# A convolution, attention and mixture-of-experts kernel: VectorE's steps in another order, experts among the short jobs, ranks in 16 bits

### What is the reference?

```python
x = x + conv3x3(group_norm(x, groups=32), weight) + bias          # NCHW, 128 -> 128 channels
t = to_tokens(x)                                                  # (32, 1024, 128)
u = layer_norm(t)
q = z_ring(u.reshape(heads=16, d=8) + rx_theta)                   # products of cosines: queries, keys, values
a = softmax(q @ q.T / sqrt(8)) @ q                                # per image and head, 1024 x 1024
x1 = layer_norm(u + a @ w_comb.T + b_comb) * g1 + beta1
h = relu((cos(x1[..., :8]) * cos(ry_theta)) @ w1.T + b1)          # 512 hidden
t = t + layer_norm(x1 + h @ w2.T + b2) * g2 + beta2
v = layer_norm(t)
p = softmax(v @ router_w + router_b); top two of 8 experts, their weights renormalised
t = t + sum of (v @ expert_w[e] + expert_b[e]) * p[e] over the two
return from_tokens(t)
```

### Which lines change?

VectorE's steps get other slots: the normalised and padded image is made in slots 1 to 3 of the next step instead of slots 58 to 60, the second half of the tokens is normalised in slot 4 of the next step, the group moments are cut in two, the divisions of the sums move later, and the first passes of the cosines go from slots 62 and 1 to 6 into slots 12 to 16. Two experts go to slots 43 and 44, ahead of the turn of the gates, and the two bias jobs stand between experts. GpSimd makes the angles in the next step, behind the features. The comparisons that rank the experts are stored as bfloat16, with a copy of their table of earlier experts. The load of the image waits for the same job as before, but is no longer tied to the "pre" stage alone.

```diff
     jobs += [(38, "finish", "route", 0, 0)]
     jobs += [(39 + i, "conv", "tokens", i, 0) for i in range(2)]
     jobs += [(41 + i, "keys", "key", i, 0) for i in range(2)]
-    jobs += [(43, "finish", "turn_gates", 0, 0)]
-    jobs += [(44 + i, "finish", "expert_bias", i, 0) for i in range(2)]
+    jobs += [(45, "finish", "turn_gates", 0, 0)]
+    jobs += [(47 + 2 * i, "finish", "expert_bias", i, 0) for i in range(2)]
     jobs += [(at, "finish", "expert", n // 2, n % 2)
-             for n, at in enumerate((46, 47, 48, 49, 52, 53, 54, 55, 56, 57, 58, 59, 61, 62, 63))]
+             for n, at in enumerate((43, 44, 46, 48, 52, 53, 54, 55, 56, 57, 58, 59, 61, 62, 63))]
     jobs += [(50 + n, "attend", "combine", 0, n) for n in range(2)]
     jobs += [(60, "finish", "image", 0, 0)]
...
         logits = sb("logits", [128, BLOCKS, EXPERTS])
         top = sb("top", [128, BLOCKS])
         below = sb("below", [128, BLOCKS, EXPERTS])
-        ahead_of = sb("ahead_of", [128, BLOCKS, EXPERTS, EXPERTS])
-        tied = sb("tied", [128, BLOCKS, EXPERTS, EXPERTS])
+        ahead_of = sb("ahead_of", [128, BLOCKS, EXPERTS, EXPERTS], BF16)
+        tied = sb("tied", [128, BLOCKS, EXPERTS, EXPERTS], BF16)
         rank = sb("rank", [128, BLOCKS, EXPERTS])
         weight = sb("weight", [128, BLOCKS, EXPERTS])
...
@@ -406,11 +407,9 @@
                         wait(sp, scores_ready, step * PAIRS)
                     sp.wait_ge(spill_done[1], 16 * MOVES * step + 16 * MOVES)
                     move_keys(1)
-                if "pre" in stages:
-                    if "conv" in stages:
-                        sp.wait_ge(job_taken, base + where["conv", 1, 6] + 1)
-                    else:
-                        wait(sp, job_taken, base)
+                if "conv" in stages and ("pre" in stages or "attend" not in stages):
+                    sp.wait_ge(job_taken, base + where["conv", 1, 6] + 1)
                     sp.dma_start(image[:], x[step + OFFSET["pre"], :, :]).then_inc(image_loaded, 16)
                 if "keys" in stages:
                     at = step + OFFSET["keys"]
...
@@ -681,7 +680,9 @@
             def mix(base, where, blk):
 
 
-                pool.wait_ge(job_taken, base + (where["expert", blk, 1] + 1))
+                behind = [("expert", blk, 1)] + ([("expert_bias", blk // 4, 0)] if blk < BLOCKS - 1 else [])
+                pool.wait_ge(job_taken, base + (max(where[which] for which in behind) + 1))
                 pair = gated[:, blk % 2, :, :]
                 link(nc.gpsimd.tensor_tensor(pair[:, 0, :], pair[:, 0, :], pair[:, 1, :], ALU.add))
...
                     if "finish" in stages:
 
                         pool.wait_ge(feature_ready, finish + 1)
+                    make_angle(keyed, keyed_phase, 0)
+                    make_angle(keyed, keyed_phase, 1)
                     bias_residuals(keyed, keyed_phase, 0)
                     bias_residuals(keyed, keyed_phase, 1)
                 if "finish" in stages:
@@ -738,22 +740,17 @@
                     mix(base, where, 1)
                 if "conv" in stages:
                     layer_rstd(0, conv, 1)
+                if "finish" in stages:
+                    mix(base, where, 2)
+                    mix(base, where, 3)
+                if "attend" in stages:
+                    layer_rstd(1, step, 0)
                 if "pre" in stages:
                     pool.wait_ge(group_stats_ready, pre + 1)
                     link(nc.gpsimd.tensor_tensor(group_rstd[:, 0:1], group_stats[:, 1, 0:1], eps[:, 0:1], ALU.add))
                     nc.gpsimd.tensor_tensor(group_rstd[:, 1:2], group_rstd[:, 0:1], minus_half[:, 0:1],
                                             ALU.pow).then_inc(group_rstd_ready, 1)
                 if "finish" in stages:
-                    mix(base, where, 2)
-                if "conv" in stages:
-                    make_angle(conv, conv_phase, 0)
-                if "finish" in stages:
-                    mix(base, where, 3)
-                if "conv" in stages:
-                    make_angle(conv, conv_phase, 1)
-                if "attend" in stages:
-                    layer_rstd(1, step, 0)
-                if "finish" in stages:
                     for blk in range(4, 7):
                         mix(base, where, blk)
...
@@ -812,27 +809,30 @@
                     link(nc.vector.bn_stats(pixel_stats[:, 1, :], image[:, HALF:TOKENS]))
                     link(nc.vector.bn_aggr(channel_stats[:], pixel_stats[:].rearrange("p a s -> p (a s)")))
 
-            def group_moments():
-
-
+            def group_moments(part):
+                means, spreads = (turned_stats[:, n, :].rearrange("p (g c) -> p g c", c=GROUP_CHANNELS) for n in range(2))
+                if part == 1:
+                    link(nc.vector.tensor_tensor(deviation[:], deviation[:], deviation[:], ALU.mult))
+                    link(nc.vector.tensor_tensor(deviation[:], deviation[:], spreads, ALU.add))
...
+                    return
                 link(nc.vector.tensor_copy(spread_stats[:], channel_stats[:].unsqueeze(2).broadcast_to([C, 2, 32])))
                 link(nc.vector.transpose(turned_stats[:].rearrange("p v c -> p (v c)"),
                                          spread_stats[:].rearrange("p v c -> p (v c)")))
-                means, spreads = (turned_stats[:, n, :].rearrange("p (g c) -> p g c", c=GROUP_CHANNELS) for n in range(2))
...
@@ -857,10 +857,10 @@
                 if ends_half:
                     last.then_inc(stats_ready[layer], 1)
 
-            def normalise(layer, at, half, source, target):
+            def normalise(layer, at, half, source, target, quarters=range(4)):
 
                 dve.wait_ge(rstd_ready[layer], 2 * at + (half + 1))
-                for blk in range(4 * half, 4 * half + 4):
+                for blk in range(4 * half + quarters.start, 4 * half + quarters.stop):
                     last = nc.vector.tensor_scalar(target[:, blk, :], source[:, blk, :], token_stats[:, layer, blk, 0:1],
                                                    rstd[:, layer, blk:blk + 1], ALU.subtract, ALU.mult)
...
@@ -960,7 +960,7 @@
                     link(nc.vector.tensor_tensor(tied[:], other, own, ALU.is_equal))
                 elif part == 1:
                     nc.vector.tensor_tensor(ahead_of[:], other, own, ALU.is_gt)
-                    link(nc.vector.tensor_tensor(tied[:], tied[:], is_earlier[:].unsqueeze(1).broadcast_to(all_pairs),
+                    link(nc.vector.tensor_tensor(tied[:], tied[:], is_earlier16[:].unsqueeze(1).broadcast_to(all_pairs),
                                                  ALU.mult))
                 else:
...
@@ -985,8 +984,9 @@
                 nc.vector.scalar_tensor_tensor(gate_parts[:, :, 1, :], by_half, DATA_SCALE, gate_parts[:, :, 0, :],
                                                ALU.mult, ALU.subtract).then_inc(gate_parts_ready, 1)
 
-            def unscale_gates():
-
+            def unscale_gates(at):
+                dve.wait_ge(gates_ready, at + 1)
                 link(nc.vector.tensor_scalar(gates_unscaled[:], gates[:], unscale[:, 1:2], None, ALU.mult))
 
...
                     if "attend" in stages:
                         if group == 12:
                             place_values(1, step, 0)
-                        if group == 42:
+                        if group == 48:
                             divide_sums(step, 0)
-                        if group == 43:
+                        if group == 49:
+                            divide_sums(step, 2)
+                        if group == 50:
+                            turn_context(0)
+                        if group in (53, 54):
+                            if group == 53:
+                                made("combine", 0, 1)
+                            token_moments(1, attended, range(2 * group - 106, 2 * group - 104), group == 54)
+                        if group == 57:
                             divide_sums(step, 1)
-                        if group == 48:
-                            divide_sums(step, 2)
-                        if group == 49:
-                            turn_context(0)
-                        if group in (52, 53):
-                            if group == 52:
-                                made("combine", 0, 1)
-                            token_moments(1, attended, range(2 * group - 104, 2 * group - 102), group == 53)
-                        if group == 61:
-                            normalise(1, step, 0, attended, normed1).then_inc(normed1_ready, 1)
+                        if group == 59:
+                            normalise(1, step, 0, attended, normed1, range(0, 2))
+                        if group == 60:
+                            normalise(1, step, 0, attended, normed1, range(2, 4)).then_inc(normed1_ready, 1)
                     if "finish" in stages:
                         if group == 0:
...
@@ -1153,7 +1155,7 @@
                         if group == 37:
```

(64 more changed lines are left out.)

### Where does the old version spend its time?

The page is one execution under the profiler, slowest core; times in us unless marked ns, Lnnn a source line. Parts: engine busy times, 40 slices in busy tenths (PEclk is TensorE's granted clock), DMA queues, the critical chain, the costliest instruction groups (busy, mean ns, idle before and its releaser), DMA issues.

```text
span 4497.7 us, 89727 instructions
## 1 busy us (share of the span) xinstructions
PE 4128.3 (92%) x32580; PEld 1307.7 (29%) x32580; DVE 3407.3 (76%) x7788; ACT 3899.4 (87%) x4129; POOL 1888.1 (42%) x2058
## 2 busy tenths in 40 slices
PE   1899999999999999999999999999999999999994
PEld 0222233333223333223332222332223333223222
DVE  6368787778877777888777787777787777787655
ACT  0799999989989989899999989998899999999990
POOL 1124443344443344443345444345444345454324
PEclk7999999999999999999999999999999999999996
DMA  2011111101111101111101111101111101111100
GB/s 58 20 38 48 43 39 48 39 29 43 48 34 48 45 24 43 48 34 48 46 22 43 48 34 48 47 22 42 48 34 48 48 29 35 48 40 37 43 15 10
DMA packets 82297, 176.00 MB, mean 39 GB/s; under 512 B 6288, under 2 KB 7640, under 8 KB 81856
## 3 DMA queue, kind: packets, MB, share of 16 engines
q1 hardware_dynamic: 79568, 169.24, 11.6%
q10 hardware_dynamic: 2288, 0.92, 0.1%
HBM read 86.18 MB, written 83.89 MB: 38 GB/s over the span
## 4 chain that ended last, share of the span: by engine, by line
PE 60%; DVE 19%; ACT 12%; issue 6%; POOL 1%; DMA 1%; SPq 0%; DVEq 0%; ACTq 0%; POOLq 0%
PE sums_acc L476 26%; ACT probs L636 12%; PE scores L456 9%; PE bank L503 8%; PE bank L567 7%; PE bank L551 6%; DVE normed_of L864 3%; DVE hidden L1083 2%; DVE normed L864 1%; PE bank L517 1%; DVE turned L1062 1%; DVE tokens_of L1060 1%; PE bank L529 1%; DVE normed L997 1%; DVE context L1018 1%
## 5 line engine op out<-in xcount | busy, mean ns | idle before, releaser
L636 ACT ACTIVATE probs<-scores 128x1024 f32<-128x1024 f32 x4096 | 3897.7, 1035 | 483.5 <-PE scores L456 432.9
L476 PE MATMUL sums_acc<-probs,values 128*32 128x512 f32 x16384 | 2102.5, 604 | 1.0 <-DVE sums L1009 0.7
L456 PE MATMUL scores<-queries,keys 32*128 32x512 f16 x8192 | 809.6, 385 | 61.5 <-ACT probs L636 41.1
L686 POOL TENSOR_TENSOR hidden<-hidden 128x512 f32<-128x512 f32 x256 | 353.9, 1382 | 1039.4 <-DVE hidden L1083 1039.4
L476 PEld LDWEIGHTS sums_acc<-probs,values 128*32 128x32 f32 x16384 | 365.2, 108 | 625.6 <-issue 553.7
L661 POOL TENSOR_TENSOR variance<-token_stats,eps 128x4 f32<-128x4 f32 x256 | 103.0, 403 | 1055.1 <-DVE token_stats L856 1055.1
L567 PE MATMUL bank<-w_expert,normed 128*128 128x512 f16 x1500 | 414.1, 385 | 105.3 <-DVE hidden L1083 64.6
L456 PEld LDWEIGHTS scores<-queries,keys 32*128 32x128 f16 x8192 | 206.0, 91 | 934.7 <-ACT probs L636 591.6
L1083 DVE TENSOR_TENSOR hidden<-bank,gates_unscaled 128x512 f32<-128x512 f32 x500 | 343.2, 686 | 163.4 <-PE bank L567 148.8
L503 PE MATMUL bank<-padded,w_conv 128*128 128x512 f16 x1674 | 417.2, 389 | 50.0 <-DVE padded L847 50.0
L864 DVE TENSOR_SCALAR normed<-attended,token_stats,rstd 128x128 f32<-128x128 f32 x512 | 200.0, 453 | 120.9 <-POOL rstd L663 120.9
(11 more groups left out here) (208 smaller groups left out, 4100.9 us busy)
## 6 DMA issues: line engine op xcount, KB each, us to landing
key_rows<-turned SPq DMA_DIRECT2D x128, 256.0 KB
query_rows<-turned SPq DMA_DIRECT2D x128, 256.0 KB
keys<-key_rows SPq DMA_DIRECT2D x128, 256.0 KB
queries<-query_rows SPq DMA_DIRECT2D x128, 256.0 KB
image<-in_x SPq DMA_DIRECT2D x32, 512.0 KB, 3.6
out_image<-image_out SPq DMA_DIRECT2D x32, 512.0 KB, 3.0
sums<-in_conv_w SPq DMA_DIRECT2D x1, 576.0 KB, 5.3
probs<-in_expert_w SPq DMA_DIRECT2D x1, 512.0 KB, 7.7
```

The costliest lines, as they stand in the source:

```text
L456: last = nc.tensor.matmul(scores[pair % 3][:, head % 2 * HALF:(head % 2 + 1) * HALF], keys[rows, quad, 128 * blk:128 * (blk + 1)], queries ...
L476: last = nc.tensor.matmul(sums_acc[STRIP * head:STRIP * (head + 1), :], values[:, blk, 8 * (quad // 2) + 2 * head + quad % 2, :], probs[:, ...
L636: nc.scalar.activation(probs[:, at % RING, :], scores[at % 3][:, :], ACT.Exp, scale=SCORE_SCALE).then_inc(probs_ready, 1)
L686: link(nc.gpsimd.tensor_tensor(pair[:, 0, :], pair[:, 0, :], pair[:, 1, :], ALU.add))
```

### How long did it take before?

| what | before |
|---|---|
| median of three runs | 4516.88 us (4497.1 to 4516.94) |
| profiled execution, its own time | 4499.47 us |
| its span in the trace | 4497.7 us |
| PE (TensorE matmul) busy | 4128.3 us, 92% |
| ACT (ScalarE) busy | 3899.4 us, 87% |
| DVE (VectorE) busy | 3407.3 us, 76% |
| POOL (GpSimd) busy | 1888.1 us, 42% |
| chain that ended last, by engine | PE 60%, DVE 19%, ACT 12%, issue 6% |
| granted TensorE clock | 0.98 of full speed in the mean |

### What happened to the run time?

New time over old: 0.986, so faster.

| | before | changed |
|---|---|---|
| median | 4516.91 us (4 runs) | 4448.84 us (4 runs, 4445.17 to 4453.59) |
| profiled execution, its own time | 4499.47 us | 4453.59 us |
| its span in the trace | 4497.7 us | 4451.8 us |
| ratio to before | | 0.986, 95% interval 0.9832 to 0.9889 |

The kernel is 68 us faster in the medians and 45.9 us in the two profiled executions. The profiled execution of before lies 17 us under its median; why, no trace shows.

A forecast was written before the change was run, and what follows sets the result against it. TensorE works 127.95 us of a 133.60 us steady step; 4.53 us of stalls less 0.3, 0.5, 0.8, 1.0 and 0.3, plus 0.4, gives 2.0 to 2.5 us, times some 31 steps: from 4516.88 to 4440 us, range 4375 to 4505.

The forecast's parts named there:

- The stalls of the experts and the gates, slots 42 to 63: TensorE's steady-step waits on VectorE, 4.53 us: gates' 0.91 gone, moments' 1.84 down to perhaps 0.3, normalisations' 1.78 to perhaps 0.5.
- four stalls of TensorE: Per step: 1.84 us behind group moments and late combine, 0.80 normalising tokens, 0.98 normalising attended tokens, 0.91 at the gates' turn.
- slots 55 to 57: These now hold group moments, a division and the placed values, which should stop TensorE for about 0.8 us.
- mixing long and short jobs: In the steady step, the even mix of long and short jobs may add 0.4 us of gain.
- The padded image: Made at slots 1 to 3, its 1.22 us last pass follows the moments, so the convolution waits 1.0 us.
- the cosine passes ahead of the take at slot 12: Cosine passes ahead of the take at slot 12 may cost another 0.3 us a step.
- Ranks in 16 bits: They shorten VectorE's gate chain; counted inside the first term, with no size of their own in the prediction.
- the first term: At the turn of the gates, their chain gets an expert or two to hide behind: 0.91 us a step gone.

### Why the time came out near the forecast, and which steps of it failed

The forecast was 4440 us, all of it from the steady step: 2.0 to 2.5 us in each of 31 steps. The kernel took 4448.84 us, but the step is only 0.42 us shorter in the profiled executions, and 0.8 us in two more traces of the same steady steps. Even if all that the medians gained beyond the ends (68 us less 38) lay in the 31 images after the first, it would be about 1.0 us a step, an estimate and half of what was forecast. The near hit is luck: the gain in the step was set too high, and the gain at the start and the end, about 38 us in the traces, was left out.

**Main cause.** Two things made the kernel faster. One is VectorE's and the jobs' new order: with the early load of the image taken back, the rest of the change ran in 4473.11 us against 4515.0 before, 41.9 us. In the traces 33 us of it show: 7.9 in the first image, 5.2 before the first and after the last exponential, and about 20 in the other images. The other is the early load: taken back it costs 24.3 us, done alone in the kernel before it brings 21.5 us. Before, the second image's load stood in SyncE's list behind the key moves of the first and was issued at 92.75 us instead of 42.12 us, and TensorE stood 35.33 us for that image instead of 9.14 us.

**The stalls of the experts and the gates, slots 42 to 63: right.** The forecast took four stalls of TensorE, 4.53 us a step, and left 0.8 of them (0.3 and 0.5), with 0.8 us new for slots 55 to 57 and 0.4 us back from mixing long and short jobs. All four are gone, a single new wait of 0.72 us stands there, behind the group moments alone, and by the exponentials' starts slots 42 to 63 and 0 to 3 are 4.70 us shorter. That is more than the 3.3 us forecast. The mechanism was right and the remainders were set too high.

**The padded image: right.** 1.0 us of waiting of the convolution was forecast, because the last pass over the image now follows the token moments. The trace shows 1.13 us, and slot 6 is 1.19 us longer.

**The step that failed: the cosine passes ahead of the take at slot 12 were put at 0.3 us.** Slots 12 to 27 became 3.10 us longer. TensorE stands 1.94 us for the features that VectorE has yet to take out of the one spare bank. Timeline of VectorE in the changed kernel:

```profile
2930.36 0.69 DVE L1087 COPY image_out<-bank 128x512 f32<-128x512 f32 x1 [1.16 <-PE bank L516]
2930.97 2.30 DVE L943 COPY values<-product 128x256 f32<-128x256 f32 x2
2933.19 0.68 DVE L894 TENSOR_SCALAR scratch<-scratch 128x1024 f32<-128x1024 f32 x1
2933.91 0.69 DVE L896 TENSOR_SCALAR scratch<-scratch 128x1024 f32<-128x1024 f32 x1
2934.73 0.69 DVE L1066 COPY feature_t<-bank 72x1024 bf16<-72x1024 bf16 x1
```

and of GpSimd beside it:

```profile
2930.56 1.28 POOL L704 TENSOR_TENSOR normed_of<-normed_of,bias_combine 128x512 f32<-128x512 f32 x1
2931.80 1.32 POOL L706 TENSOR_TENSOR tokens_of<-tokens_of,offset 128x512 f32<-128x512 f32 x1
```

The two passes take 1.4 us, and the two copies of the values ahead of them 2.30 us, where a copy's median is 0.29 us. They run while GpSimd adds. In the kernel before, the same two copies met only the end of one add, which began at 2430.71 us, and took 0.69 us; timeline of VectorE, then of GpSimd, before:

```profile
2432.11 0.69 DVE L943 COPY values<-product 128x256 f32<-128x256 f32 x2
...
2430.71 1.72 POOL L705 TENSOR_TENSOR tokens_of<-tokens_of,offset 128x512 f32<-128x512 f32 x1
2432.52 1.41 POOL L703 TENSOR_TENSOR normed_of<-normed_of,bias_combine 128x512 f32<-128x512 f32 x1
```

What put more adds there is the change itself: GpSimd now makes the angles (two adds, 2.51 us) behind the features and ahead of its four other adds. The forecast had no term for that either. With the two passes put behind the features' take the wait there fell from 1.94 to 0.43 us, so the passes are 1.5 us of it and the longer copies the rest.

The Trainium skill, "SBUF — State Buffer", section "SBUF: two separate sides", says that VectorE and GpSimd share one pair of ports, which a VectorE instruction needs in a two-port mode or with two inputs in SBUF, and that whichever starts first holds the pair for its whole instruction while the other waits. The rows above agree: the second copy ends at 2933.27 us, 0.15 us behind the second add's end at 2933.12 us. No run here took GpSimd's adds away altogether.

The rest of the loss is the clock. After the standstill the granted clock is often halved (2.4 to 1.2 GHz). Windows around the same wait in two neighbouring steps (us, PE busy, PEld, DVE, ACT, POOL, clock):

```profile
2261.00:2264.80 3.80, 1.85 (x19) 0.50 (x16) 3.64 (x6) 2.61 (x3) 1.23 (x1) 1.00 0.50 172
2264.80:2268.20 3.40, 3.10 (x26) 0.61 (x25) 3.15 (x4) 2.80 (x3) 0.00 (x0) 1.00 0.26 102
...
2394.00:2397.50 3.50, 1.55 (x14) 0.31 (x13) 3.34 (x5) 2.33 (x3) 0.96 (x1) 1.00 0.47 156
2397.50:2400.90 3.40, 3.40 (x18) 0.53 (x17) 2.89 (x4) 1.94 (x2) 0.00 (x0) 0.50 0.28 106
```

Both steps have the same wait of 1.95 us. In the first the clock stays at 1.00 and the step is 132.80 us; in the second it falls to 0.50 for 3.4 us, TensorE gets 18 matmuls done where 26 went through, and the step is 133.70 us. Of 25 steps of the changed kernel 17 had such a drop, and their slots 12 to 27 took 34.2 us against 33.07 us in the other 8; the drops are thus 0.8 of the 3.10 us. In two more traces of the same steady steps, with the load taken back and with the ranks in 32 bits, 9 and 8 of 25 had one. The kernel before had none in slots 12 to 27 and six elsewhere. The forecast had no term for it. The Trainium skill, "TensorE: Matmul & The Clock Gate", section "What's actually happening", describes these two levels and their dependence on how busy TensorE has been; the rows agree on the levels and that a thinly used stretch comes first.

Three runs with the same work in other places show that the loss in slots 12 to 27 comes from VectorE's work ahead of these takes. With the passes put behind the features' take the wait moved to the first hidden chunk (1.75 us) and the kernel was 18 us slower than the changed one. With the padded image put ahead of the moments its wait vanished, the one for the features grew to 2.74 us, and the kernel was 12 us slower. With the angles and the two passes moved to where VectorE had stood idle, ahead of the convolution's take, the features' wait vanished and so did the clock's drops after it, and the kernel took 4393.44 us, 55 us less than the changed one.

**Ranks in 16 bits as part of the first term: wrong, if harmless.** They shorten VectorE's work by 0.53 us a step, but with them back in 32 bits the kernel took 4447.65 us, the same.

**The steps that are missing.** The forecast had no term for the start and the end. The early load gives 21.5 to 24.3 us there. In addition, the first image takes 7.6 us less, since VectorE comes sooner to the third image's statistics (3.4 us behind the first exponential in the run with the load taken back, 8.0 us before, where the second half of the tokens and the first cosine pass stood ahead of them), and 4.2 us less are left after the last exponential (7.9 and 3.5 us with the load taken back, so both belong to the new order).

**What stays open.** With the load taken back the profiled executions differ by 33 us and the medians by 41.9 us. All but two of the other runs of the kernel before took 12 to 22 us more than its profiled one, and no trace shows those runs. Nor does a trace show what decides whether the clock falls behind a given wait.

### What carries over to other kernels?

Read the first hundred microseconds apart from the steady step: a transfer that stands late in one in-order list can cost as much as a stall repaired thirty times (here 21.5 to 24.3 us in all), and it shows as a single long wait. Before moving a step of an engine out of a crowded stretch, add up what stands ahead of each take where it lands, with the durations that it has beside the other engines, and not only the sum of work; a move that ends at the next take in a chain saves nothing. Where TensorE's standing becomes longer at one place, look at the granted clock just behind it, since it adds to the wait.

### What did the runs show of the hardware?

A standstill of 1.95 us of TensorE in a stretch where it worked 1.55 of 3.5 us was followed by 3.4 us at half the granted clock, though not in every step (17 of 25 in the changed kernel's trace, 9 and 8 of 25 in two more of the same steady steps), and cost 0.9 us more in that step. Removing one wait ahead of it made this worse: with 2.74 us of standing at the features the clock was halved for 116.0 us in 25 images instead of 68.3, 37.5 and 34.1. Two VectorE copies of 128x256 float32 took 2.30 us beside two adds of GpSimd and 0.69 us where they met only the end of one; a copy's shortest time was 0.28 us.
